# The second tile's products leave in 28 stores with four under way, in place of 14 with two

## The edit

The list of chunk lengths of the second tile is replaced by one with 28 entries, most of them half of an old one, and the number of its stores that may be under way goes from two to four. The first tile's cuts stay. The sums of both lists are 496.

```diff
-TAPER = (62, 56, 50, 45, 40, 36, 32, 29, 26, 24, 24, 24, 24, 24)
-IN_FLIGHT = 2
+TAPER = (31, 31, 28, 28, 25, 25, 22, 23, 20, 20, 18, 18, 16, 16, 14, 15, 13, 13, 12, 12, 12, 12, 12, 12, 12, 12, 12, 12)
+IN_FLIGHT = 4
```

## The program it belongs to

```python
# x: (2048, 32, 64) float32, W: (64, 64) float32
def _L0_rec_ref(x, W):
    f = x.shape[1]
    i_idx, j_idx = jnp.triu_indices(f, k=1)
    xw = jnp.einsum('bfe,ed->bfd', x, W)
    return xw[:, i_idx, :] * x[:, j_idx, :]
```

## The kernel as it stood

| what | value |
| --- | --- |
| median of 3 runs | 104.62 us (104.61 to 104.73) |
| the profiled execution's time | 104.49 us |
| its span, slowest core (all cores) | 102.7 us (101.5 to 102.7) |
| VectorE busy | 71.6 us, 70%, 77 instructions |
| ScalarE busy | 10.5 us, 10% |
| TensorE busy | 14.6 us, 14% |
| main DMA queue | 4608 packets, 34.67 MB, 94.3% of 16 engines |
| memory written, read | 32.51 MB, 2.16 MB |

### One profiled run, no edit

One profiled execution on the slowest core, in us unless ns is written; L12 is line 12 of the kernel. 1 busy time (PEld: TensorE's weight loads), 2 busy tenths in 40 slices (PEclk: granted clock), 3 DMA queues, 4 the chain that ended last, 5 costly groups with the idle time before them and its releaser, 6 DMA issues.

```text
span 102.7 us, 398 instructions; the slowest of 8 cores (101.5 to 102.7 us)
## 1 busy us (share of the span) xinstructions
PE 14.6 (14%) x96; PEld 13.5 (13%) x96; DVE 71.6 (70%) x77; ACT 10.5 (10%) x20; POOL 0.7 (1%) x6
## 2 busy tenths in 40 slices
PE   0189999600000000000000000000000000000000
PEld 0069999500000000000000000000000000000000
DVE  0029999999999999999999999999996000000000
ACT  4033587600000000000000000000000000000000
POOL 2000000000000000000000000000000000000000
PEclk9999999975555555555555555555555555555555
DMA  1999999999999999999999999999998998798994
GB/s 29 293 262 367 410 377 357 336 337 359 367 347 373 352 352 347 351 346 354 352 368 330 359 351 349 344 372 344 347 350 316 346 392 345 310 382 337 354 354 191
DMA packets 4610, 34.70 MB, mean 338 GB/s; under 512 B 512, under 2 KB 640, under 8 KB 2944
## 3 DMA queue, kind: packets, MB, share of 16 engines
q1 hardware_dynamic: 4608, 34.67, 94.3%
HBM read 2.16 MB, written 32.51 MB: 338 GB/s over the span
## 4 chain that ended last, share of the span: by engine, by line
DVE 67%; DMA 6%; issue 2%; DVEq 0%; SPq 0%
DVE products L252 67%; DMA W_x_sb<-x 6%; SPq L131 0%; DVEq L90 0%; DVEq L249 0%; DVEq L239 0%; DVEq L234 0%
## 5 line engine op out<-in xcount | busy, mean ns | idle before, releaser
L252 DVE TENSOR_TENSOR products<-xw_sb,x_sb 128x192 f32<-128x192 f32 (+23 forms) x42 | 36.0, 939 | 0.0
L252 DVE TENSOR_TENSOR products<-xw_sb,W_x_sb 128x896 f32<-128x896 f32 (+27 forms) x30 | 31.1, 1118 | 0.0
L189 PE MATMUL xw_ps<-W_x_sb,xT_sb 128*128 128x128 f32 x62 | 9.9, 309 | 0.0
L252 DVE TENSOR_TENSOR products<-xw_first,W_x_sb 128x960 f32<-128x960 f32 (+3 forms) x5 | 4.6, 966 | 7.0 <-PE xw_first L189 6.1
L189 PEld LDWEIGHTS xw_ps<-W_x_sb,xT_sb 128*128 128x128 f32 x62 | 9.1, 222 | 0.4 <-ACT xT_sb L210 0.3
L210 ACT COPY xT_sb<-xT_ps 128x512 f32<-128x512 f32 (+2 forms) x10 | 5.0, 503 | 5.7 <-PE xT_ps L177 5.7
L215 ACT COPY xw_sb<-xw_ps 128x512 f32<-128x512 f32 (+2 forms) x9 | 4.7, 527 | 3.3 <-PE xw_ps L189 3.3
L177 PE MATMUL xT_ps<-identity,W_x_sb 128*128 128x128 f32 x16 | 4.1, 389 | 4.7 <-DMA W_x_sb<-W_x 4.4
L177 PEld LDWEIGHTS xT_ps<-identity,W_x_sb 128*128 128x128 f32 x16 | 2.9, 202 | 4.9 <-issue 4.4
L177 PE MATMUL xT_ps<-identity,x_sb 128*128 128x128 f32 x16 | 2.4, 273 | 0.0
L177 PEld LDWEIGHTS xT_ps<-identity,x_sb 128*128 128x128 f32 x16 | 1.9, 141 | 0.0
## 6 DMA issues: line engine op xcount, KB each, us to landing
out<-products SPq DMA_DIRECT2D x2, 2112.0 KB, 13.8
out<-products SPq DMA_DIRECT2D x5, 768.0 KB, 4.1
out<-products SPq DMA_DIRECT2D x1, 2368.0 KB, 13.4
out<-products SPq DMA_DIRECT2D x1, 2240.0 KB, 15.1
out<-products SPq DMA_DIRECT2D x1, 1984.0 KB, 17.5
out<-products SPq DMA_DIRECT2D x1, 1792.0 KB, 18.7
out<-products SPq DMA_DIRECT2D x2, 832.0 KB, 6.7
out<-products SPq DMA_DIRECT2D x1, 1600.0 KB, 9.5
```

The costliest lines, as they stand in the source:

```text
L189: last = nc.tensor.matmul(to, xT_sb[s % 2][:, m, :], W_sb, start=True, stop=True)
L252: last = nc.vector.tensor_tensor(products[:, place:place + n, :], one.to_broadcast([LANES, n, E]), x_sb[t][:, j:j + n, :], ALU.mult)
```

## Timing with the edit

Run time went up by 1.0%.

The change made the kernel slower: 105.78 us median of 4 runs (105.45 to 106.05) against 104.62 us, a ratio of 1.0102 with a 95% interval of 1.0071 to 1.0134. The profiled execution took 105.77 us, its slowest core spans 104.0 us, and the eight cores span 102.0 to 104.0 us (101.5 to 102.7 before).

What follows compares the result with a forecast made beforehand. The prediction took the transfer of products to memory, at a rate set by what cores share there, to bound the second half: 104.6 - 0.15 (recovered) + 0.05 (more stores) = 104.5 us, range 103.9 to 105.1.

Steps and rivals of the forecast that it cites:

- The path is the transfer of the products: Second half of the run: transfer of products to memory bounds it; VectorE stops in slice 31, some 79 us in.
- the sync queue's 42.8 us of waiting: Drain: the sync queue was said to wait 42.8 us, in 12 waits, for earlier second-tile stores to land.
- The amount under way stays the same: Second tile's stores: two of 24 pairs against four of 12; three quarters instead of half stay queued when one lands.
- A filled gap doesn't become bytes: Drain: gaps turned into bytes would give 2.6 us; disbelieved, since shared memory looks to set the rate.
- 0.15 us comes back where a core falls to a share of 0.83: Drain, where a core moves 338 GB/s: 4% over 4 us could come back, about 0.15 us.
- 14 more stores cost 0.05 us: Second tile: 14 more stores, with half-length packets and more completions, charged 0.05 us, judged by small early first-tile stores.
- The strongest way to a slower end: DMA engines: shorter stores' completions cost some 0.035 us apiece, 14 times, giving 105.1 us; slower by over 0.2%: 0.26.

## Review

### Why the prediction was wrong

The forecast was 104.5 us, a little less than before; measured were 105.78 us, 1.0% slower. The main cause is that the 16 DMA engines of a core no longer end together. The last store's last completion came 0.84 us after the mean of its 16 completions, averaged over the cores, and 0.22 us before the change. I call this distance the tail. It grew by 0.62 us, of the 0.85 us by which the mean span of the cores grew. Where the 28 stores were kept and only the refill was made in pairs, the tail fell to 0.30 us and the ratio to the kernel before on the same chip to 1.0026; with three stores under way in place of four, to 0.21 us and 1.0036. Where the 14 long stores were kept and three allowed under way in place of two, the tail grew to 1.15 us and the ratio to 1.0094.

Step by step:

- The path is the transfer of the products, and VectorE is off it: right. VectorE stopped in the same slice and the drain after it set the end. One row was misread on the way: of the sync queue's 42.8 us of waiting the forecast says that they lie in the drain, which is some 24 us long. They are spread over the whole second tile. In the kernel before, from 79 us on, it is

```profile
SPq L157 <- DMA out<-products: 17.1, 8, 3.1
```

- The amount under way stays the same, two stores of 24 pairs or four of 12: true in bytes and wrong as a reason for indifference, and this is the step that failed. The forecast saw that three quarters in place of half stay queued when a store lands, and took it as a chance to fill gaps. It is also the lead that a fast engine may have over the slowest when the next store is let go: 36 pairs, not 24. The sum had no term for it, and it measured 0.62 us of tail. The Trainium skill, page "DMA: Bandwidth & Descriptors", section "Why a DMA increments its semaphore by 16 and not by 1", states that the engines of one DMA finish independently and the semaphore counts them. The trace agrees: on the slowest core after, the 16 completions of the last store lie from 102.22 to 103.52 us.
- A filled gap doesn't become bytes: right. With three long stores under way the DMA share in 85 to 100 us rose to 0.98 to 1.01 on the cores and they moved 347 to 353 GB/s; the kernel before moved 350 to 366 at shares of 0.90 to 0.96. A packet of 6144 B took 274 ns there in the mean from 85 us on, and 259 ns in the kernel before. The Trainium skill's page "HBM Reference", section "Specifications (TRN2)", gives about 358 GB/s for each core of a pair that shares a memory stack, which these rates bear out.
- 0.15 us comes back where a core falls to a share of 0.83: it didn't. The gaps got no fuller in the kernels that kept the 28 stores and an even end, with shares of 0.86 to 0.95 in 85 to 100 us. In the kernel with three long stores under way they were filled, and it was slower. I read the gaps as the price of ending together, engines that wait for the slowest one and for the refill after it.
- 14 more stores cost 0.05 us: too small, and the ground for it was poor. The small stores early in the first tile ran in a stage with a filled queue. Three kernels kept the 28 stores and had an even end: refilled in pairs, with three under way, and with three for the last six stores only. They were still 0.26%, 0.36% and 0.48% above the kernel before. The interval of the first also allows no loss, but the mean spans of the three are longer by 0.50, 0.30 and 0.49 us. Of the first, 0.2 us lie behind the last completion and aren't the stores'.
- The strongest way to a slower end is the price of completions, 0.035 us apiece and 105.1 us in all: the wrong rival. No run shows 0.035 us. A completion takes 9 ns in the median of the trace, 14 of them 0.13 us on an engine. The way that came true was not among those named.

The terms as measured, then: 0.62 us for the uneven end, shown by taking it away and by making it without a single additional store; and some 0.2 to 0.5 us for the shorter stores. The two don't add up exactly. The mean completion came only 0.21 us later, and the kernels with an even end won back 0.37 to 0.57 us, not 0.62 (0.87 us of mean span lost by the changed kernel on one chip, less 0.50, 0.49 and 0.30 us on another). So the uneven end is worth 0.4 to 0.6 us of the 0.85 to 0.87 us by which the mean span grew, half to two thirds.

The measured time moved by 1.16 us and the mean span by 0.85 us, because the time is that of the slowest core. This core was 0.9 us above the mean of the eight spans in the profile after and 0.5 us before. Whether that belongs to the change is open. On another chip the distance was 0.4 to 1.4 us in six runs of the changed kernel, 1.0 us in the mean, and 0.3 to 1.0 us in eleven of the kernel before, 0.6 us in the mean.

What stays open is how the price of the short stores divides among packets, issues and the refill, and why some engines lag. It isn't the 8192 B of instructions that one engine carries at 100.1 to 102.1 us in the changed kernel: with three short stores under way they come at 100.4 to 103.0 us and the tail is 0.21 us, and with three long ones there are none at that time and the tail is 1.15 us.

With the kernel before, but each chunk of the second tile sent as four stores, 56 in place of 14, 1.85% were lost with an even end (tail 0.38 us). That isn't the price of the stores alone. The packet of instructions comes at 95.3 to 98.1 us there, with stores still to be issued, one issue lasts 0.88 to 2.51 us, and the engines pause; some 1.2 us of the 1.73 us of mean span go with that.

### What to carry to other kernels

When stores are held back by "at most N under way", what keeps the DMA engines in step is not N times the size but (N - 1) times the size, the lead that a fast engine can have over the slowest when the next store is let go. Halving the stores and doubling N, from two to four, made that half as much again. Over the second tile's last stores the 16 completions of a store lay 0.68 us apart with a lead of 24 pairs, 1.71 us with 36 and 2.70 us with 48 (three long stores under way); with 24 pairs by way of 28 stores it was 0.62 and 0.70 us. At the end of a kernel that is bound by its stores, look at the DMA share in windows of half a microsecond: a trail of 1/16 or 2/16 is one or two engines finishing alone, and a tighter gate on the last six stores removed it here, though 0.48% of loss stayed. A DMA share below 1 in such a stage is no reserve if the rate doesn't fall with it.

More stores also make the sync engine's program longer. Look when its packets of instructions come: behind the last issue they held up nothing; ahead of it an issue lasted up to 2.5 us, until just after the packet's end.

### What the runs showed of the hardware that was not expected

- A few engines make the tail. On the eight cores after, one to five engines finished the last store more than 0.3 us behind the middle one. On the slowest core 14 completions lie within 0.20 us, the next came 0.51 and the last 1.10 us later. With three long stores under way a single engine worked alone for a microsecond on the slowest core.
- A packet has a fixed part. Over the eight cores and from 85 us on, the fastest tenth of packets took at most 234 ns for 6144 B (kernel before), 121 ns for 3072 B (refill in pairs) and 65 ns for 1536 B (four short stores). Halving 6144 B saves 113 ns and halving 3072 B saves 56 ns, so 8 to 9 ns in each packet don't scale with the bytes (121 - 113 and 65 - 56). From the medians, 238, 121 and 65 ns, it would be 4 to 9 ns. The change adds 14 x 8 packets on each engine: 112 x 8 ns is 0.9 us of engine time, an estimate from these figures. It hides here: in the mean, in the same three kernels, 6144 B took 259 ns in one packet, 260 in two and 262 in four. (In the changed kernel, in two, they took 265 and 258 ns in its two traces.)
- An issue on the sync queue took 332 ns when alone and 433 ns in the median when four came in a row. While a packet of instructions was under way, one issue took 0.88 to 2.51 us, on each of eight cores.
